# Later second product and later residuals in the last layer of a four-layer conditioned network

**Profile.** One profiled execution on the slowest core, in us unless ns is written; L12 is line 12 of the kernel. 1 busy time (PEld: TensorE's weight loads), 2 busy tenths in 40 slices (PEclk: granted clock), 3 DMA queues, 4 the chain that ended last, 5 costly groups with the idle time before them and its releaser, 6 DMA issues.

```text
span 164.1 us, 2614 instructions; the slowest of 8 cores (162.8 to 164.4 us)
## 1 busy us (share of the span) xinstructions
PE 152.2 (93%) x826; PEld 130.5 (80%) x826; DVE 94.6 (58%) x150; ACT 72.9 (44%) x122; POOL 68.5 (42%) x59
## 2 busy tenths in 40 slices
PE   5459899999999999999999999999999999999970
PEld 4259899888888888888888888888887988898740
DVE  3499925944597675707239833152330564779892
ACT  3012579363335616259833330353522204892740
POOL 1438306848898985311364240333322120054350
PEclk9956999999999999999999999999999999999997
DMA  4956874899999837251143041010000000000303
GB/s 99 225 152 204 213 260 88 300 252 291 241 323 304 279 95 159 77 138 16 48 127 69 0 108 51 4 48 4 0 0 0 4 0 0 0 0 4 128 9 119
DMA packets 6972, 18.21 MB, mean 111 GB/s; under 512 B 1216, under 2 KB 1872, under 8 KB 6704
## 3 DMA queue, kind: packets, MB, share of 16 engines
q1 hardware_dynamic: 5296, 11.69, 25.9%
q0 software_dynamic: 1664, 6.37, 12.8%
HBM read 17.00 MB, written 1.05 MB: 110 GB/s over the span
## 4 chain that ended last, share of the span: by engine, by line
PE 82%; DVE 9%; issue 3%; DMA 3%; ACT 1%; DVEq 1%; SPq 0%; ACTq 0%
PE turn L893 51%; PE xp L893 21%; PE rank L893 8%; DMA w0raw<-w0t 3%; DVE w0i L673 2%; DVE gl L643 1%; DVE w0sel L666 1%; PE turn L902 1%; DVE gh L841 1%; PE xp L967 1%; DVE tgm L749 1%; DVE x3s L643 0%; DVE w0pick L341 0%; ACT graw L613 0%; DVE b1l L643 0%
## 5 line engine op out<-in xcount | busy, mean ns | idle before, releaser
L893 PE MATMUL turn<-xth,wgh 128*128 128x512 f32 (+1 forms) x88 | 34.6, 393 | 0.2 <-issue 0.2
L893 PE MATMUL turn<-xth,wgl 128*128 128x512 f32 (+1 forms) x88 | 34.5, 392 | 0.0
L893 PE MATMUL turn<-xtl,wgh 128*128 128x512 f32 (+1 forms) x88 | 34.3, 390 | 0.0
L661 DVE TENSOR_TENSOR actf<-turn,sil 128x512 f32<-128x512 f32 (+1 forms) x11 | 7.6, 691 | 38.8 <-PE turn L893 37.2
L893 PE MATMUL xp<-wdh,actr 128*128 128x512 f32 (+3 forms) x98 | 28.1, 370 | 0.0
L408 POOL TENSOR_TENSOR actr<-actf,actr 128x512 fp32r<-128x512 f32 (+1 forms) x11 | 15.6, 1421 | 26.6 <-ACT actr L474 26.5
L408 POOL TENSOR_TENSOR btl<-btraw,bth 128x512 fp32r<-128x512 f32 (+1 forms) x11 | 14.0, 1274 | 24.2 <-ACT bth L474 24.2
L643 DVE TENSOR_TENSOR wgl<-wgraw,wgh 128x1024 fp32r<-128x1024 f32 (+1 forms) x11 | 15.9, 1446 | 8.2 <-ACT wgh L474 7.0
L502 ACT ACTIVATE sil<-turn 128x512 f32<-128x512 f32 (+1 forms) x11 | 6.6, 598 | 30.5 <-PE turn L893 22.1
L893 PEld LDWEIGHTS xp<-wdh,actr 128*128 128x128 f32 (+1 forms) x98 | 17.4, 189 | 2.7
L893 PEld LDWEIGHTS turn<-xtl,wgh 128*128 128x128 f32 (+1 forms) x88 | 16.3, 185 | 3.8
(11 more groups left out here) (137 smaller groups left out, 295.2 us busy)
## 6 DMA issues: line engine op xcount, KB each, us to landing
wgraw<-wgu_t SPq DMA_DIRECT2D x10, 512.0 KB
wdraw<-wd_t SPq DMA_DIRECT2D x10, 256.0 KB
xraw<-x SPq DMA_DIRECT2D x2, 512.0 KB, 6.7
out<-fo SPq DMA_DIRECT2D x3, 256.0 KB, 2.2
wgraw<-wgu_t SPq DMA_DIRECT2D x1, 384.0 KB
w0raw<-w0t SPq DMA_DIRECT2D x1, 256.0 KB, 4.6
b1raw<-b1t SPq DMA_DIRECT2D x1, 256.0 KB, 5.9
a1raw<-a1t SPq DMA_DIRECT2D x1, 256.0 KB, 7.9
```

The source lines that it names most:

```text
L661: nc.vector.tensor_tensor(actf[0:m, c % 2, :], bank(("up", c))[0:m, :], sil[0:m, c % 2, :], ALU.mult).then_inc(s_mul, 1)
L893: return nc.tensor.matmul(dst, stat, mov, start=start, stop=stop, skip_group_check=True)
```

**Old kernel.**

| what | us |
|---|---|
| median of 3 runs | 166.57 (165.97 to 166.75) |
| the profiled execution, its own time | 166.12 |
| its span on the slowest core | 164.4 |
| busy TensorE matmul / VectorE / ScalarE / GpSimd | 152.2 / 94.6 / 72.9 / 68.5 |
| granted TensorE clock from 139.0 to 160.0 us | 1.00 of full speed |
| TensorE busy from 147.37 to 154.40 us | 7.03 of 7.03 |
| TensorE busy from 157.10 to 160.00 us | 1.85 of 2.90 |

**Task.**

```python
x = x + einsum('bct,bcd->bdt', x, W0[id0])                       # L0
x = x + einsum('bnr,bor->bno', einsum('bni,bri->bnr', x, B1[id1]), A1[id1])   # L1, rank 16
gate, up = (x @ W.T + 0.5 * lora(x) for W in (W_gate, W_up))     # L2, 512 -> 1376
act = silu(gate) * up
x = x + act @ W_down.T + 0.5 * lora_down(act)
h = gelu(einsum('bct,bch->bht', x * cmask, W_sess[s]) + b_sess[s])  # L3, 32 -> 64 per sample
x = x + (einsum('bht,hs->bst', h, W2) + b2) * tmask
```

**Modification.** TensorE does part 1's second product after part 4's adapter matmul instead of before part 4's kept sums. Part 3's hidden values go to a bank of `xp` instead of `turn[2]`, and the first products of parts 2 to 4 get other waits. Each group has an output buffer of its own. VectorE does bias and mask of parts 1 and 2 later. GpSimd does its part of part 3's gelu split before the residual of part 1, and the residuals of parts 1 and 2 wait for VectorE's part of the last gelu split.

```diff
--- before.py
+++ after.py
@@ -203,7 +203,7 @@
         x3s = place("x3s", [P, 2, 2, T], R32)
         graw = place("graw", [P, 2, 2, T], F32)
         gh, gl = place("gh", [P, 2, 2, T], R32), place("gl", [P, 2, 2, T], R32)
-        fo = place("fo", [P, 2, T], F32)
+        fo = place("fo", [P, G, T], F32)
 
 
 
@@ -229,7 +229,7 @@
             if n < G - 1:
                 return [[turn[0], turn[1]], [turn[2], rank]][n % 2][h][:]
             w = PARTS[n][2]
-            return (rank if n == LATE else turn[2])[:, h * w:(h + 1) * w]
+            return (rank[:] if n == LATE else xp[:, G - 2, :])[:, h * w:(h + 1) * w]
 
         def mlp_out(n):
 
@@ -383,7 +383,7 @@
             for n, (g, _, _) in enumerate(PARTS):
 
                 sp.wait_ge(*((s_f2, n + 1) if n < G - 1 else (s_f2_last, n - G + 2)))
-                sp.dma_start(out[g * P:(g + 1) * P, steps_of(n)], fo[:, g % 2, steps_of(n)]).then_inc(d_out[g % 2], 16)
+                sp.dma_start(out[g * P:(g + 1) * P, steps_of(n)], fo[:, g, steps_of(n)]).then_inc(d_out[g % 2], 16)
             for i, done in enumerate(d_out):
                 sp.wait_ge(done, 16 * len([g for g, _, _ in PARTS if g % 2 == i]))
 
@@ -459,13 +459,14 @@
             def residual(n):
 
                 pool.wait_ge(s_f1, n + 1)
-                nc.gpsimd.tensor_tensor(fo[:, n % 2, :], x3_kept(n), fo[:, n % 2, :], ALU.add).then_inc(s_f2, 1)
+                nc.gpsimd.tensor_tensor(fo[:, n, :], x3_kept(n), fo[:, n, :], ALU.add).then_inc(s_f2, 1)
 
             gelu_low(0)
             gelu_low(1)
             residual(0)
+            gelu_low(3)
+            pool.wait_ge(s_gl_dve, 2)
             residual(1)
-            gelu_low(3)
             residual(2)
 
         @block.scalar
@@ -851,15 +852,13 @@
                 g, t = PARTS[n][0], steps_of(n)
                 dve.wait_ge(s_o, n + 1)
                 dve.wait_ge(s_tmask, g + 1)
-                if g >= 2:
-                    dve.wait_ge(d_out[g % 2], 16)
-                nc.vector.scalar_tensor_tensor(out=fo[:, g % 2, t], in0=mlp_out(n), scalar=b2col[:, 0:1],
+                nc.vector.scalar_tensor_tensor(out=fo[:, g, t], in0=mlp_out(n), scalar=b2col[:, 0:1],
                                                in1=tmask[:, g, t], op0=ALU.add, op1=ALU.mult).then_inc(s_f1, 1)
 
             def residual(n):
                 g, t = PARTS[n][0], steps_of(n)
                 dve.wait_ge(s_f1, n + 1)
-                nc.vector.tensor_tensor(fo[:, g % 2, t], x3_kept(n), fo[:, g % 2, t], ALU.add).then_inc(s_f2_last, 1)
+                nc.vector.tensor_tensor(fo[:, g, t], x3_kept(n), fo[:, g, t], ALU.add).then_inc(s_f2_last, 1)
 
             x3_low(0)
             x3_keep(0)
@@ -873,15 +872,15 @@
             x3_keep(2)
             bias_and_mask(0)
             x3_low(3)
-            bias_and_mask(1)
             gelu_high(2)
             gelu_low(2, (0, 1))
             x3_low(4)
+            bias_and_mask(1)
             gelu_high(3)
             gelu_low(3)
-            bias_and_mask(2)
             gelu_high(4)
             gelu_low(4, (0, 1))
+            bias_and_mask(2)
             bias_and_mask(3)
             bias_and_mask(4)
             residual(3)
@@ -1027,8 +1026,10 @@
             def layer3_a(n):
                 if n == 0:
                     pe.wait_ge(s_w3l, 1)
-                if n >= 2:
-                    pe.wait_ge(s_f1, before(n) + 1)
+                if n == 2:
+                    pe.wait_ge(s_f1, 1)
+                if n == G - 1:
+                    pe.wait_ge(s_x3f, G - 1)
                 g = PARTS[n][0]
                 for h in range(2):
                     pe.wait_ge(s_x3l, 2 * n + h + 1)
@@ -1041,7 +1042,7 @@
                 if n == G - 1:
                     pe.wait_ge(s_x3f, 2)
                 if n == LATE:
-                    pe.wait_ge(s_gelu, 2 * LATE)
+                    pe.wait_ge(s_f1, 2)
                 g, t = PARTS[n][0], steps_of(n)
                 for h in range(2):
                     o = HID * (1 - h)
@@ -1110,7 +1111,6 @@
             downs_half(G - 1, (0, 1, 2, 3, 4))
             layer3_b(0)
             down_adapter(G - 1)
-            layer3_b(1)
             pe.wait_ge(s_x3f, 1)
             pe.wait_ge(s_identr, 1)
             for part in (kept_h, kept_l):
@@ -1121,6 +1121,7 @@
             layer3_a(G - 1)
             downs_half(LATE, (3, 4))
             down_adapter(LATE)
+            layer3_b(1)
             layer3_b(2)
             layer3_a(LATE)
             layer3_b(G - 1)
```

**After the run.** New time over old: 1.0075, so slower.

The changed kernel took 166.97 us (median of 15 runs, 166.55 to 169.1) against 165.88 us for the kernel before (15 runs, 165.31 to 166.75) taken alongside: a ratio of 1.0075, 95% interval 1.0050 to 1.0101. The ratio compares the mean times, without the one run of 169.1 us, which fell in a slower state of the chip. The change is slower by about 1.1 to 1.2 us.

What follows compares the result with a forecast made beforehand. TensorE sets the pace until part 2's second product, then waits for short VectorE and ScalarE chains. Last store at about 162.75 instead of 162.3, plus the same landing: about 0.5 us later, 167.0 us, range 165.8 to 168.0.

Steps and rivals of the forecast that it cites:

- TensorE gains nothing from doing the product later: Before part 2's first product: TensorE idles about 1.2 us, gains about 0.2 us, pays 1.39 us behind the last adapter matmul.
- The first product of the last part stays within 0.3 us: TensorE, last part: despite the moved product, its first product starts within 0.3 us of where it was.
- The collision of the last gelu subtractions with GpSimd's residual goes: VectorE's last two gelu subtractions: without GpSimd's third residual the pair ends about 0.85 us earlier, near 159.4 instead of 160.26.
- Two residuals in series, then stores in order: GpSimd's two residuals, 1.27 us each, end about 162.0; the third store goes at about 162.05, the last at about 162.75.
- The same landing: Kernel's end: the time behind the last store's issue stays as before, so the end comes about 0.5 us later.

**Why the prediction was right in direction, near the time by luck, and short on the loss.**

The measured 166.97 us and the forecast 167.0 us agree, but the forecast was made from a median of 166.57 us for the kernel before; beside the changed kernel that one took 165.88 us. The forecast loss was 0.4 us and the measured one 1.1 us: that the two times agree is luck, a start 0.7 us too high and a loss 0.7 us too small. The largest chance (0.45) stood on a change within 0.5%; slower by more, which came, had 0.37.

The main cause of the slower time is that GpSimd's residuals of parts 1 and 2 now start only behind VectorE's last gelu split (the rounding and subtracting of the last part's gelu), one after the other, and that three quarters of the output are stored behind that split. Measured from layer 2's first adapter matmul ("the point" from here on), that gelu split ends 0.51 us earlier than before (22.02 instead of 22.53 us), but from there to the end the kernel needs 5.89 instead of 4.19 us. With those two residuals left out, and everything else as changed, the split ended at the same 22.02 us and the rest took 4.40 us; the ratio to the kernel before was 0.9967 instead of 1.0075.

- **TensorE gains nothing from doing the product later** (forecast: it idles about 1.2 us ahead of part 2's first product, which keeps its wait). Right: it waited 1.26 us and started at 151.09 instead of 151.13 us.
- **The first product of the last part stays within 0.3 us** (forecast). Wrong: it started at 156.99 instead of 156.28 us. The six matmuls were paid in full behind the last adapter matmul, and the waits there that they could have filled were mostly gone, because a collision ahead of them was gone too: part 2's cast took 0.43 us instead of 1.45, now that GpSimd's residual of part 1 no longer ran beside it. With the product alone put back, that first product started 1.36 us earlier than in the changed kernel, the last gelu split ended 0.66 us earlier, and the ratio was 1.0039. Put back, the split ends 1.17 us earlier than before the change (21.36 instead of 22.53 us), with the moved product only 0.51 us: the move took more than half of that gain.
- **The collision of the last gelu subtractions with GpSimd's residual goes** (forecast: the two end 0.85 us earlier). The mechanism was right, the pair took 0.89 instead of 1.73 us; its end came only 0.55 us earlier, 159.71 instead of the forecast 159.4, because of the later start above.
- **Two residuals in series, then stores in order** (forecast: third store at 162.05, last at 162.75 us). The mechanism was right, the size too small: 162.48 and 163.37. The residuals started 0.47 us later than forecast, since the split ended later and GpSimd needed another 0.21 us to start; the two issues between the third store and the last took 0.42 and 0.47 us from start to start, not 0.34.
- **"The same landing"** behind the last store was a term with no volume in it. In the kernel before, 256 KB were left to move behind the last residual; here it was 512 KB, and 768 KB behind the last gelu split. From the last issue to the span's end it took 2.2 instead of 2.05 us. So, in the traced core, about 0.6 us of the shortfall is the later last issue (163.37 instead of 162.75) and about 0.2 the landing. How far the volume binds was seen when part 2 was stored last: the DMA engines were then 99% busy at 361 GB/s for two microseconds, and the end came only 0.39 us earlier where 0.75 was expected.

The late residuals can't simply be undone either. Done as early as possible in the changed order, they gave back 0.49 us (ratio 1.0035): the stretch behind the last gelu split fell to 4.10 us, but the split itself ended 1.30 us later, in a collision with both residuals. With the product put back as well, the end did not get better (27.71 us behind the point, 27.38 to 27.56 on the four cores on which the TensorE clock fell later; before: 26.72). By the trace, that remainder lies ahead of the split's end, which comes 0.79 us later than before: VectorE's subtraction of part 3 loses 0.56 us to GpSimd's share of the same split, which now begins first, and the cast of the last part 0.42 us to the residual of part 1, which before was done 5 us earlier. That putting GpSimd's order back would recover it was not tried, and what made its share begin first stays open.

The Trainium skill, in "SBUF — State Buffer", section "Who interferes with whom", says that a VectorE instruction with two SBUF inputs contends with a GpSimd instruction that reads SBUF, that one in a two-port mode contends with GpSimd as well, and that the order of issue decides who is blocked. The traces here agree: the subtractions with both inputs in SBUF went from 0.43 to 0.99 us and the cast from 0.29 to 0.70 us beside GpSimd, while the bias and mask with an input in PSUM kept 0.74 to 0.75 us.

**What to carry to other kernels.**

When work that no one waits for is moved behind the last critical instruction to get out of its way, add up everything that then becomes ready after it: its own serial length, and the bytes that must still be stored. Here 0.84 us of collision (1.73 to 0.89 us for the last two gelu subtractions) were traded for a stretch from the last gelu split to the end that is 1.70 us longer. And a filler taken from a place where TensorE has to wait anyway is not moved for free: part 1's second product was 1.39 us of work in a wait of 1.26 us, and moved behind the last adapter matmul it put off the first product of the last part by 1.36 us, measured against the same kernel with it put back.

**What the runs showed of the hardware.**

- **Stores that piled up at the end moved at about 360 GB/s.** With part 2 stored last, output left one core at 361 GB/s for two microseconds with the DMA engines 99% busy. By an estimate from that rate, each 256 KB takes 0.7 us there. It costs that only while the engines have no idle time left: with the two residuals left out, 512 KB instead of 256 became ready behind the last gelu split, and the rest took only 0.21 us longer. The Trainium skill, in "DMA: Bandwidth & Descriptors", section "Specifications", gives about 358 GB/s as the limit of HBM per core; this stretch is within 1% of it, though half a microsecond with the two residuals left out ran at 389 GB/s, and no run shows what sets the rate.
- **Of VectorE and GpSimd, the one that starts first keeps its time.** Both do a subtraction of part 3's gelu split. On all eight cores of the kernel before, VectorE's began 0.03 to 0.15 us ahead and took 0.42 to 0.43 us, GpSimd's 0.86 to 0.99; on all eight of the changed one GpSimd's began 0.05 to 0.06 us ahead and took 0.73 us, VectorE's 0.95 to 0.96. In the changed kernel that cost VectorE nothing, since it then waited another 0.43 us for ScalarE's gelu of the last part.
- **The TensorE clock can fall just ahead of the last matmuls, on some cores of a run and not on others.** In the changed kernel with the product put back and the residuals no longer held back, VectorE's last residual ended near 25.2 us behind the point on four cores and near 25.6 on the other four. The stretches of core 1 and then core 4 of that run, 1.5 us each from the same places in the work (stretch, us, busy PE, PEld, DVE, ACT, POOL, granted clock, DMA share, GB/s):

```profile
157.50:159.00 1.50, 0.72 (x4) 0.54 (x4) 1.50 (x3) 0.36 (x1) 1.50 (x2) 0.95 0.00 0
159.00:160.50 1.50, 0.77 (x2) 0.50 (x2) 1.40 (x3) 0.00 (x0) 1.17 (x1) 0.50 0.44 168
```

```profile
155.80:157.30 1.50, 0.72 (x4) 0.54 (x4) 1.50 (x3) 0.35 (x1) 1.50 (x2) 1.00 0.00 0
157.30:158.80 1.50, 0.47 (x2) 0.30 (x2) 1.40 (x3) 0.00 (x0) 1.17 (x1) 1.00 0.44 169
```

TensorE did the same work in both, with the same gaps up to 159 us, but core 1 had the lower of the two levels (0.50, which is 1.2 GHz) from about 159 us on. The first matmul behind a gap then took 0.55 instead of 0.36 us, and the end came about 0.5 us later (27.93 instead of 27.44 us behind the point). In the changed kernel, the clock stayed at 1.00 through the idle 1.26 us ahead of part 2's first product. No run here shows why the cores differ.
